# Self-attention scores of four heads at a time instead of two, in a decoder layer on eight cores

## The edit

The scores of four heads are made together, on the four row tiles, once the minima of the four heads before are done; the minima, copies and transposes are ordered in groups of four to fit. The five first loads, no longer four, come in quarters, so the cross-attention's first key weights do too; their splits stand elsewhere in the order. Two of the four context remainders move from GpSimd to VectorE. The splitting of value units, two splits of value weights and one key transpose stand elsewhere. In the second head of each half of cross-attention, the query turns and scores of the next head stand at other places. The diff, cut to its core:

```diff
--- before.py
+++ after.py
@@ order_of_work @@
-    order = [("VP", 0)] + [("S", j) for j in range(0, QUAD, 2)] + [("VP", i) for i in range(1, KT)]
+    order = [("VP", 0)] + [("S", 0)] + [("VP", i) for i in range(1, KT)]
     order += [("CH", i) for i in range(KT)]
-    order += [("WS", (LOADS.index(("K", 0)), 0)), ("E", 0), ("E", 1), ("WS", (LOADS.index(("K", 0)), 1)), ("E", 2), ("E", 3),
-              ("CL", 0), ("CL", 1), ("VB", 0), ("CL", 2), ("CL", 3), ("S", QUAD), ("T", 0), ("T", 1)]
+    order += [("E", 0), ("E", 1), ("WS", (LOADS.index(("K", 0)), 0)), ("E", 2), ("WS", (LOADS.index(("K", 0)), 1)), ("E", 3),
+              ("CL", 0), ("CL", 1), ("VB", 0), ("S", QUAD), ("T", 0), ("T", 1)]
...
-    transposed, made, halves, attended = {11: 0, 15: 1, 21: 2, 25: 3}, [], [], []
-    values_split = (8, 10, 12, 16)
+    transposed, made, halves, attended = {11: 0, 15: 1, 20: 2, 25: 3}, [], [], []
+    values_split = (8, 10, 12, 13)
     for j in range(QUAD, SA_HEADS):
...
-        if j < 4 * QUAD + 2 or j >= 4 * QUAD and j % 2 == 0:
+        place = j % QUAD
+        if j < 4 * QUAD + 2 or place >= 2:
...
-        order.append(("E", j))
         if j in (4, 5):
             order.append(("WS", (LOADS.index(("K", 0)), j - 2)))
+        if place < 3:
+            order.append(("E", j))
+        if place == 2:
+            order.append(("E", j + 1))
+        if j in (4, 5):
+            order.append(("CL", j - 2))
...
-        order.append(("T", j - LAG))
-        if j < SA_HEADS - AHEAD and j % 2 == 0:
-            order.append(("S", j + AHEAD))
-        order += [("KR", u) for u in before] + [half for half in halves_before if half[0] == "VL"]
+        if place == 3 and j + 1 < SA_HEADS:
+            order.append(("S", j + 1))
+        order += [("T", t) for t in ([j - LAG], [j - LAG], [], [j - LAG - 1, j - LAG])[place]]
+        order += [("KR", u) for u in before] + [half for half in halves_before if half[0] != "KL"]
...
-        if unit_done is not None:
+        if unit_done is not None and UNITS[unit_done][1] == "K":
             order.append(("KV", unit_done))
-            if UNITS[unit_done][1] == "K":
-                made = [unit_done]
-            else:
-                halves.append(("VL", unit_done))
+            made = [unit_done]
+        elif unit_done is not None:
+            halves += [("KV", unit_done), ("VL", unit_done)]
@@ attend @@
-            turned = ("QT", h // 2 + 1) if h % 2 == 0 and h + 2 < KVH else None
+            turned = ("QT", h // 2 + 1) if h == 2 else None
             output = ("W", h - 1) if h > first else None
+            if h == first + 1:
+                steps = [("TT", (h, 0)), ("TT", (h, 1)), output, ("QT", h // 2 + 1), ("TT", (h, 2)), ("OO", (h, 0)), ("XS", (h + 1, 0)),
+                         ("RT", h), ("XE", (h + 1, 0)), ("OO", (h, 1)), ("XS", (h + 1, 1)), ("XR", (h + 1, 0))]
...
+                order.extend(steps)
+                continue
@@ staged_in @@
-            if l < SLOTS:
-                eng.wait_ge(chunk_in[l][i], 16)
+            slot, turn = l % SLOTS, l // SLOTS
+            if l < IN_PIECES:
+                eng.wait_ge(chunk_in[slot][i], 16 * (turn + 1))
             else:
-                eng.wait_ge(slot_in[l % SLOTS], 16 * (l // SLOTS))
+                eng.wait_ge(slot_in[slot], 16 * (turn - (slot < IN_PIECES - SLOTS)))
@@ sync @@
                 if l >= SLOTS:
                     consumed(sp, l - SLOTS)
+                if l >= IN_PIECES:
                     sp.dma_start(staged[:, l % SLOTS], views[what](h)).then_inc(slot_in[l % SLOTS], 16)
                 else:
                     for i in range(KT):
-                        sp.dma_start(staged[:, l, i, :], views[what](h)[:, i, :]).then_inc(chunk_in[l][i], 16)
+                        sp.dma_start(staged[:, l % SLOTS, i, :], views[what](h)[:, i, :]).then_inc(chunk_in[l % SLOTS][i], 16)
@@ gpsimd @@
-                elif what == "CL" and a >= 2:
-                    pool.wait_ge(c_his, a + 1)
-                    nc.gpsimd.tensor_tensor(cT_lo[:, a, :], staged[:, CONTEXT, a, :], f32(cT_hi[:, a, :]), ALU.subtract)\
-                        .then_inc(c_los, 1)
@@ vector @@
-                elif what == "CL" and a < 2:
+                elif what == "CL":
                     split_lo(CONTEXT, a)
@@ tensor, scores @@
-                c, i = divmod(j, QUAD)
-                m, odds = divmod(c, 2)
+                m, odds = divmod(j // QUAD, 2)
...
                 elif j >= QUAD:
-                    pe.wait_ge(s_out, j - QUAD + 2)
+                    pe.wait_ge(s_out, j)
...
-                both = [(n, slice(32 * n, 32 * (n + 1))) for n in (i, i + 1)]
-                for n, r in both:
+                four = [(n, slice(32 * n, 32 * (n + 1))) for n in range(QUAD)]
+                for n, r in four:
                     nc.tensor.matmul(bank[:, n, 0:P], q_first[r, m, :], k_first[odds][r, m, :], start=True, stop=True)
                 for q, keys, start, stop in ((q_hi, keys_hi, True, False), (q_hi, keys_lo, False, False), (q_lo, keys_hi, False, True)):
-                    for n, r in both:
+                    for n, r in four:
                         last = nc.tensor.matmul(bank[:, n, P:3 * P], q[r, m, :], keys[r, m, :], start=start, stop=stop)
```

More of the change, by code:

```diff
@@ L33 @@
 PAIRS = NQ // 2
-AHEAD, LAG = 2, 2
+LAG = 2
 XH, KVH, HD = 32, 8, 128
@@ L69 @@
 SLOTS = 4
+IN_PIECES = SLOTS + 1
 SPLITS = [l for l, (what, _) in enumerate(LOADS) if what in ("wv", "wq", "wk", "ctx", "K", "V")]
@@ L153, in attend @@
             summed = [("QS", h // 2 + 1)] if h % 2 == 0 and h + 2 < KVH else []
-            turned = ("QT", h // 2 + 1) if h % 2 == 0 and h + 2 < KVH else None
+            turned = ("QT", h // 2 + 1) if h == 2 else None
             output = ("W", h - 1) if h > first else None
+            if h == first + 1:
+                steps = [("TT", (h, 0)), ("TT", (h, 1)), output, ("QT", h // 2 + 1), ("TT", (h, 2)), ("OO", (h, 0)), ("XS", (h + 1, 0)),
+                         ("RT", h), ("XE", (h + 1, 0)), ("OO", (h, 1)), ("XS", (h + 1, 1)), ("XR", (h + 1, 0))]
+                steps += [("WS", (SECOND_VALUES, i)) for i in {1: (2, 3)}.get(h, ())]
+                steps += [("XE", (h + 1, 1)), ("OO", (h, 2)), ("XR", (h + 1, 1)), ("OT", h)]
+                if GH <= h < GH + KT - 1:
+                    steps.append(("PB", h - GH + 1))
+                order.extend(steps)
+                continue
             steps = [products[0]]
@@ L158, in attend @@
             steps += [("XE", (h + 1, 0))] * more + summed + [("XS", (h + 1, 1)), ("XR", (h + 1, 0))] * more
-            steps += [("WS", (SECOND_VALUES, i)) for i in {1: (2, 3)}.get(h, ())]
             if h == last:
@@ L338, in build @@
         xt_ps, xt_hi, xt_lo = t.sem("xt_ps"), t.sem("xt_hi"), t.sem("xt_lo")
-        c_los = t.sem("context_los_pool")
         w_his, c_his, lo_vector, lo_pool = t.sem("w_his"), t.sem("c_his"), t.sem("w_los_vector"), t.sem("w_los_pool")
@@ L382, in consumed @@
                 n = SPLITS.index(l)
[L383 to L386, removed]
+                if n < ON_VECTOR:
                     eng.wait_ge(lo_vector, KT * (n + 1))
@@ L1124, in part @@
                 pe.wait_ge(lo_pool, KT * (load - ON_VECTOR) + i + 1)
-                if u == 0 and i < 2:
+                if u == 0:
                     pe.wait_ge(lo_vector, KT * (ON_VECTOR - 1) + i + 1)
-                elif u == 0:
-                    pe.wait_ge(c_los, i - 1)
                 rows = (cT_hi[:, i, tokens(n)], cT_lo[:, i, tokens(n)]) if n < CT else \
```

## The computation

```python
x = layernorm(x + attn(x))                 # 32 heads of 16, ALiBi slopes, causal; x is (2, 256, 512)
x = layernorm(x + xattn(x, ctx_4096))      # 32 query heads, 8 key/value heads of 128; keys are ctx (512) and x (256)
x = layernorm(x + ffn(x))                  # permuted columns, 16 blocks of 32 -> 128 -> 32, gelu

# attn
qkv = x @ w_attn + b_attn
scores = einsum('bhqd,bhkd->bhqk', q, k) / 16
scores = where(rel <= 0, scores + slope[h] * rel, -inf)      # rel = key position - query position
out = einsum('bhqk,bhkd->bqhd', softmax(scores), v) @ w_proj + b_proj
```

## Baseline

| | before |
|---|---|
| time, median of 3 runs (lowest to highest) | 255.14 us (254.11 to 257.55) |
| the profiled execution: its time / span of its slowest core | 255.09 us / 253.2 us |
| spans of the 8 cores | 248.9 to 253.2 us |
| mean granted TensorE clock of the cores | 0.980 to 0.995 |
| busy over the span: TensorE products / VectorE / ScalarE / GpSimd | 235.1 / 136.1 / 130.1 / 89.1 us |
| in the chain that ended last: TensorE / issue / VectorE / GpSimd | 58% / 12% / 8% / 7% |

### Its profile

How to read it: one execution, slowest core, us unless ns; L and a number is a source line. 1 busy time by engine, 2 the same in 40 slices (tenths; PEclk the granted TensorE clock), 3 DMA queues, 4 the chain that set the end, 5 groups by cost and what they waited for, 6 DMA issues and landing times.

```text
span 253.2 us, 4494 instructions; the slowest of 8 cores (248.9 to 253.2 us)
## 1 busy us (share of the span) xinstructions
PE 235.1 (93%) x1569; PEld 176.5 (70%) x1569; DVE 136.1 (54%) x380; ACT 130.1 (51%) x318; POOL 89.1 (35%) x116
## 2 busy tenths in 40 slices
PE   7899979999888999999979999999999996999991
PEld 7798657786666665658568476788887576777770
DVE  2689945688797436545467173233333564463322
ACT  3599765699685411265577173233434464465220
POOL 5006591755120001268035230303354447533000
PEclk9999986999999999999999999999999999999997
DMA  5999958000500002227590599700000669000000
GB/s 135 298 202 328 284 176 248 5 0 1 168 3 3 0 1 80 88 31 300 171 323 5 129 296 304 269 3 0 0 3 0 125 140 341 20 0 4 0 3 21
DMA packets 17714, 28.55 MB, mean 113 GB/s; under 512 B 3598, under 2 KB 4252, under 8 KB 17692
## 3 DMA queue, kind: packets, MB, share of 16 engines
q1 hardware_dynamic: 17612, 28.19, 38.1%
q10 hardware_dynamic: 80, 0.07, 0.1%
HBM read 28.12 MB, written 0.13 MB: 112 GB/s over the span
## 4 chain that ended last, share of the span: by engine, by line
PE 58%; issue 12%; DVE 8%; POOL 7%; ACT 6%; DMA 5%; SPq 2%; POOLq 0%; ACTq 0%; DVEq 0%
PE bank L223 10%; PE bank L225 9%; PE bank L224 9%; PE bank L1235 5%; PE bank L1279 4%; PE bank L1243 3%; DMA staged<-in_w_attn 3%; PE bank L1212 3%; PE bank L1181 3%; PE bank L1149 3%; ACT s_self L668 2%; DMA perm_cols_i<-in_perm 2%; PE bank L1171 2%; DVE s_self L869 2%; SPq L480 1%
## 5 line engine op out<-in xcount | busy, mean ns | idle before, releaser
L668 ACT ACTIVATE s_self<-s_self,nm_self 128x128 f32<-128x128 f32 x64 | 28.4, 445 | 11.2 <-DVE nm_self L869 10.4
L578 POOL TENSOR_TENSOR k_inv<-k_ms,minus_half 128x4 f32<-128x4 f32 x12 | 12.1, 1011 | 51.8 <-DVE k_ms L905 51.5
L955 DVE TENSOR_REDUCE x_nm<-bank 128x1 f32<-128x768 f32 x16 | 15.3, 954 | 13.7 <-PE bank L1235 13.5
L743 ACT ACTIVATE pT_hi<-bank 128x512 fp32r<-128x512 f32 x24 | 13.6, 597 | 16.1 <-PE bank L1243 15.5
L975 DVE TENSOR_TENSOR pT_lo<-bank,pT_hi 128x512 fp32r<-128x512 f32 x24 | 15.8, 684 | 8.5 <-ACT pT_hi L743 7.7
L869 DVE CUSTOM_DVE_ANT_0 s_self<-bank,distance 128x128 f32<-128x128 f32 x64 | 19.7, 348 | 0.0
L1149 PE MATMUL bank<-ident,s_self 128*128 128x128 f32 x96 | 17.0, 287 | 2.4 <-DVE k_lo L914 1.4
L892 DVE COPY pT_self<-bank 128x384 f32<-128x384 f32 x24 | 13.2, 554 | 10.3 <-PE bank L1149 10.2
L1149 PEld LDWEIGHTS bank<-ident,s_self 128*128 128x128 f32 x96 | 12.3, 148 | 8.3 <-issue 2.4
L734 ACT ACTIVATE prob<-bank,x_nm 128x768 f32<-128x768 f32 x16 | 14.5, 904 | 5.5 <-DVE x_nm L955 5.4
L914 DVE SCALAR_TENSOR_TENSOR k_lo<-bank,norm_weights,k_hi 128x512 fp32r<-128x512 f32 x12 | 9.0, 751 | 14.4 <-ACT k_hi L705 14.3
(11 more groups left out here) (242 smaller groups left out, 642.0 us busy)
## 6 DMA issues: line engine op xcount, KB each, us to landing
staged<-in_Wq SPq DMA_DIRECT2D x8, 1024.0 KB, 8.1
staged<-in_Wo SPq DMA_DIRECT2D x8, 1024.0 KB, 8.6
staged<-in_w_attn SPq DMA_DIRECT2D x12, 256.0 KB, 7.6
staged<-in_Wk SPq DMA_DIRECT2D x2, 1024.0 KB, 10.1
staged<-in_Wv SPq DMA_DIRECT2D x2, 1024.0 KB, 10.7
staged<-in_ctxT SPq DMA_DIRECT2D x4, 256.0 KB, 12.0
staged<-in_w_proj SPq DMA_DIRECT2D x1, 1024.0 KB, 15.0
x_rows<-in_x SPq DMA_DIRECT2D x2, 256.0 KB, 2.9
```

The lines of the kernel that those rows point to most:

```text
L668: nc.scalar.activation(s_sb[:, i, b:e], s_sb[:, i, b:e], ACT.Exp, bias=nm[:, c % 2, i, qt:qt + 1], scale=-1.0, accum_out=rsum[:, c % 4, i, ...
L955: nc.vector.tensor_reduce(xnm[:, n % 4:n % 4 + 1], bank[:, 2 * tt:2 * tt + 2, 0:HALF], AX.XY, ALU.min)\
```

## A guess before measuring

TensorE was taken to set the pace from about 36 to 90 us, with VectorE and ScalarE not far from full. Sum: 255.1 - 3.5 - 1.3 - 1.0 - 0.3 + 1.0 = 250.0 us, range 246.0 to 254.3 us.

## On the chip

New time over old: 1.0166, so slower.

| | before | after |
|---|---|---|
| time, median of 4 runs each (lowest to highest) | 254.64 us (254.11 to 257.55) | 258.69 us (258.20 to 259.15) |
| ratio, 95% interval | | 1.0166 (1.0127 to 1.0204) |
| the profiled execution: its time / span of its slowest core | 255.09 / 253.2 us | 258.20 / 256.4 us |
| busy over the span: TensorE products / VectorE / ScalarE / GpSimd | 235.1 / 136.1 / 130.1 / 89.1 us | 231.9 / 137.3 / 130.4 / 86.7 us |

The kernel became 1.7% slower, with 3.2 us less TensorE work in it. In a few executions the cores of one die ran at a lower clock than the others; the ratios leave these out, and so does the time of the run with two pairs back to back.

What follows compares the result with a forecast made beforehand.

Steps and rivals of the forecast that it cites:

- Stalls of 1.0 us in all: Self-attention: next four scores wait for all four minima and VectorE has little left over; new stalls add 1.0 us.
- Four tiles save 0.5 us a group: Self-attention scores: four tiles at once take 1.04 us instead of 1.54; seven groups give 3.5 us, 5.4 at most.
- The start: Kernel start: key weights in pieces and two context remainders moved to VectorE shorten waits, counted as 1.3 us.
- 1.0 us of clock: From 20 to 60 us: if TensorE waits less at the start, part of its low clock goes, counted as 1.0 us.
- The later query turns: Cross-attention: the later query turns are worth perhaps 0.3 us.
- The strongest other way: Seven self-attention groups: minima and copies stop TensorE some 0.8 us each, four tiles save hardly anything; about 258 us, no separate chance.
- Its second condition: Self-attention scores, in the way to about 258 us: four tiles take hardly less than two pairs.
- The clock as a rival cause: Rival theory of the experiments, not a forecast term: TensorE's lower clock at 70 to 90 us; no chance given.

Runs made afterwards that it cites:

- the run with two pairs back to back: The changed kernel, same order and waits, with the scores of four heads issued as two pairs, one behind the other: 258.45 us, ratio 1.0137.

## Review

### Why the prediction was wrong

The main cause: making the scores of four heads at once ties TensorE and VectorE together in series once for every four heads. The next scores wait until all four minima are done (TensorE idle 1.52 us in one hand-over), and VectorE's copies wait for transposes that stand behind these scores (idle 1.43 us). With pairs, one pair's banks are refilled while the other's minima are made. With pairs and the rest of the old order of self-attention put back, and the changed start and query turns kept, the kernel took 250.75 us instead of 258.69: the loop in groups of four costs 7.9 us. Of these, 4.7 us stand between the first minimum of head 4 and that of head 28 on cores at full clock (48.79 against 44.12 us). With groups of four kept and only the two transposes moved ahead of the scores it took 253.23 us, 5.5 us less, which shows that the order at the hand-over is most of it. With the attended values moved behind the scores as well it took 251.07 us. The moved splits of values and the moved key transpose were still in this last kernel, so they are not the cause.

- **Stalls of 1.0 us in all: this is the step that failed.** The forecast weighed busy times (VectorE 8.07 of 10 us) and did not follow one hand-over through the two engines. At full clock the stretch from the first minimum of head 4 to that of head 28 went from 44.1 to 48.8 us although TensorE worked 3.0 us less in it, so idle time of TensorE grew by 7.7 us, not by 1.0. About half of the stretch's growth (2.3 of 4.7 us) is in the three groups without attended values (one of them 6.61 to 7.66 us), the rest in those where the attended values stand ahead of the next scores (7.89 to 9.28, 8.40 to 9.39).
- **Four tiles save 0.5 us a group, 3.5 us in all: right as work, worth nothing as time.** It was even too low for one group: four tiles take 0.79 us, where two separate pairs take 0.77 us each. TensorE's work in the stretch fell by 3.0 us. But TensorE no longer set the pace, and with both hand-overs repaired groups of four took 251.07 us where pairs took 250.75. The Trainium skill, "TensorEngine Tiling (Array Packing)", PSUM Bottleneck, says that after a fourfold speedup of TensorE "PSUM copy may become bottleneck". The trace agrees so far as the engine that empties the banks now ends TensorE's wait ahead of the scores (3.2 us in two hand-overs of core 3); yet VectorE was not full (13.86 of 20 us from 40 to 60 us), and the order cost more than its rate.
- **The start: 1.3 us from loads in quarters and remainders moved to VectorE, and 1.0 us of clock with it: not borne out by the traces.** TensorE's wait for the weights' remainder is 1.7 us after 1.6; only ScalarE's wait of 2.2 us for the load is gone. At full clock the stretch with pairs and the changed start took 44.12 us, before 44.09. With pairs, start and turns changed the kernel took 250.75 us, with the turns alone 252.44, and the intervals overlap; in the profiled executions one and four of the eight cores had a clock of 0.94 from 30 to 85 us. Whether the start made such spells rarer stays open.
- **The later query turns, 0.3 us: the way was right, the size was not.** Without them the changed kernel took 260.07 us, 1.4 us more, and alone they brought the kernel before from 254.62 to 252.44 us, 2.2 us. The waits that they remove stood in the trace: 2.8 and 1.4 us in total, of which 0.5 us stayed, with a new wait of 1.2 us.
- **The strongest other way, 258 us,** had VectorE's minima and copies stop TensorE by 0.8 us in each of seven groups. It named the right mechanism, and its time was nearly that measured, in part by luck: idle time grew by 7.7 us and not by 5.6, and the four tiles did save work. TensorE's own wait for the minima is seen in two or three of the seven hand-overs, of up to 1.7 us. Its second condition, that four tiles take hardly less than two pairs, was wrong: 0.79 against 1.54 us.
- **The clock as a rival cause.** TensorE, idler, was granted less in places. Core 3 had 0.91 from 20 to 40 us, 0.83 from 70 to 80 and 0.84 from 80 to 90: together 5.1 us of full speed lost, after 3.4 us lost from 20 to 60 us before. It is not the main cause: the 4.7 us of the stretch were lost at 1.00 throughout, and in the profiled executions the core with 0.990 after the change spans 253.5 us, the two with 0.989 before it 250.5 and 249.7.

### What to carry to other kernels

Before batching work whose result another engine must drain, follow one hand-over through both engines: which instruction is the last to free the buffers, and what does the other engine wait for behind it? With only one set of buffers, as here, the larger batch turned two engines that overlapped into two that take turns, and the busy shares before the change showed nothing of it. If the batch is to stay, put what the draining engine can do meanwhile ahead of the batch; one swapped line was worth 5.5 us here.

### What the runs showed of the hardware

- Four 32-row tiles take 0.79 us for scores of four heads, two tiles 0.77 us for two: the second two heads are nearly free. The Trainium skill, "TensorEngine Tiling (Array Packing)", Key Properties, says that different tiles can load weights and multiply in parallel; the trace agrees.
- Two pairs on different tiles, issued one behind the other, overlap by themselves: 1.00 us for both, where two pairs with full-height products between them take 0.77 us each, 1.54 in all. The Trainium skill, in the same section, says that a change of tiling mode drains the engine. That fits the 0.54 us, though no run here separates a drain from the overlap of the two pairs.
- TensorE's granted clock fell in different stretches on different cores of one execution: before, 0.94 from 30 to 85 us on three cores and 1.00 on three; after, no core was above 0.97 from 30 to 95 us. These are means of its two levels, 2.4 and 1.2 GHz. On core 3 after the change TensorE had waited 2.27 us for exponentials until 86.47 us, and the products of 512 columns right behind that wait take 0.63 us, where they took 0.39 before it:

```profile
83.25 0.39 PE L238 MATMUL bank<-wv_lo,cT_hi 128*128 128x512 f32 x1
...
86.47 0.55 PE L1154 MATMUL bank<-ident,s_self 128*128 128x128 f32 x3 [2.27 <-ACT s_self L676]
...
88.53 0.63 PE L238 MATMUL bank<-wv_lo,cT_hi 128*128 128x512 f32 x1
```

That is the lower level (granted clock 0.50 from 88 to 90 us), in a stretch right behind an idle time of the engine. The rows are of the timeline, start us and busy us.
